# Four images instead of two in each causal stage of a small transformer stack, with another beginning and other expert stages

## The chip, the core and the metric

The kernel runs on one core of a Trainium2 chip. The metric is the time of one execution on the device, in microseconds (us). The engines are named as in the profile: PE multiplies matrices (PEld loads its weights), DVE and ACT work on vectors, POOL is the general engine, which here also issues the indirect transfers (a gather or scatter of rows by a list of indices), and SP only issues transfers. Every engine runs its own list of instructions; they meet at semaphores.

## The reference

Four images of 16 x 16 tokens with 192 channels go through six blocks, each added to its input. All layers have 12 heads of 16 channels.

```python
x = L0(x)                                # 14x14-window attention with relative positions, then a GELU FFN
x = x + L1(group_norm(x))                # full attention with relative positions
t = to_tokens(x)                         # 4 x 256 tokens
t = t + L2_attn(ln(t))                   # causal attention (called L2a below)
t = t + L2_ffn(ln(t))                    # rotary causal attention + 16 experts, 2 per token (L2f)
t = t + L3_attn(ln(t))                   # rotary causal attention + gated FFN of 768 (L3a)
t = t + L3_ffn(ln(t))                    # 8 experts, 2 per token, + 1 expert for all tokens (L3f)

# L2_ffn, the experts:
vals, idx = top_k(softmax(x2d @ w_router), 2)
for e in range(16):
    gate, up = split(x2d @ w_gate_up[e])           # 192 -> 2 x 384
    out += combine[:, e:e+1] * ((silu(gate) * up) @ w_down[e])
# L3_ffn:
shared_out = (silu(xf @ Wg_s) * (xf @ Wu_s)) @ Wd_s     # every token
top_vals, top_idx = top_k(xf @ W_router + expert_bias, 2)
routed_out = sum over the two picked experts, weighted by softmax(top_vals)
return shared_out + routed_out
```

## The kernel before, in words

The program is a row of 29 stages. A stage is a block in which every engine has its own list, and ends with a barrier of all engines (`stage`, L76; what an engine waits there shows as line L88). Within a stage the order is written out by hand with semaphores. Tokens stand as 8 tiles of 128 tokens, 2 tiles an image; `PAIR` is 2 images, `PT` 4 tiles. A `fill(n)` (L192) is n multiplications whose result nobody reads; they keep PE running while it waits for others.

- `first_loads` (L243) loads all of X and the constants `small`, and makes masks on DVE. `relative_setup` (L277) loads the weights of L0's FFN, of L1, L2a and L2f, clears the buffers of the first layer on POOL, normalises images 0 and 1 on DVE, makes position tables (`tables`) and the constant part of the keys (`K`, half on DVE, half on ACT), and fills the expert slots in HBM with zeros (`slots_in<-zeros`).
- `convolution_layers` (L924) is L0 and L1 in one stage. SP issues only small copies of maxima there (`sp_max`, L724).
- A causal layer (L2a, L2f, L3a) begins with `causal_setup` (L1573), and then does for each pair of images `causal_project` (L1449: queries, keys, values), `attend` (L1217), and after that `route` (L1692) in L2f or `feed_forward` (L1619) in L3a. `attend` is a pipeline over 24 units (image, tile, two heads): PE scores (L1268), DVE the maximum (L1395), ACT the exponent (L1356), PE the turn (L1293), DVE the copy (L1404), PE the weighing with V (L1304); some ten further steps drain it. Between its own steps DVE normalises the image that is done (`behind`).
- `sort_tokens` (L1775): DVE works out for each of 2 x 1024 picks its slot, sorted by expert in tiles of 128 slots. POOL scatters the tokens to their slots by 16 indirect transfers (`scatter`, L1857, issued at L1860), in L2f within this stage under a fill of 260. In L3f the scatter stands in the next stage.
- `experts` (L1906) runs 31 slot tiles. Per tile SP loads 128 rows (`xin`, L1933), PE turns them (L1959), multiplies with gate and up (L1969), turns the hidden values (L1978), multiplies with down (L1986), and ACT takes the result out (`y`, L2019), which SP stores (L1937). In L3f 8 of the 31 tiles are all tokens for the shared expert, run while POOL scatters; the other 23 hold the sorted picks.
- Results come back by 16 gathers (L1868): for L2f in L3a's `causal_setup`, under a fill of 240, for L3f at the end of `experts`. `combine` (L1873) weighs and adds the two picks of a token. A last stage stores the output.

## Time and profile before

| | |
|---|---|
| three runs | 1366.42, 1366.91, 1386.07 us; median 1366.91 us |
| the profiled execution | 1365.98 us, its span 1364.2 us |
| PE busy | 1206.3 us (88%), weight loads 857.8 us beside it |
| DVE, ACT, POOL busy | 580.2 us (43%), 391.8 us (29%), 85.6 us (6%) |
| fills on PE (L192) | 1346 of them, 183.7 us |
| DMA | 32147 packets, 57.27 MB, mean 42 GB/s |

PE is busy nearly everywhere, but a busy PE may be doing fills, and its granted clock differs by stage. So the time is read by stage. The windows shown below are stages, cut at their barriers; a row has the stretch and its length in us, then for PE, PEld, DVE, ACT and POOL the busy time and in brackets the number of instructions, then the mean clock that PE was granted as a share of full speed, the busy share of the 16 DMA engines, and GB/s.

### The profile page before, as it was taken

To read this page: it belongs to the slowest core of one execution; us is meant where nothing else is said; L and a number is where in the kernel's file an instruction comes from. 1 tells how busy PE (TensorE), PEld (TensorE's weight loads), DVE (VectorE), ACT (ScalarE), POOL (GpSimd) and SP (SyncE) were. 2 spreads that over 40 slices of the span, in tenths; PEclk is the share of its full clock that TensorE was granted. 3 is DMA by queue.
4 is the path that set the end of the run, shared out by engine and by line. 5 is a ranking of instruction groups with operands and counts; after the bars stand their busy time and mean duration, and the time that the engine had idled before them with its cause. 6 is when DMAs were issued, how large, how long until landed. Compare 5 with 4: busy or idle time off the path is not lost. (4 is left out here: it accounts for less than half of the span.)

```text
span 1364.2 us, 26986 instructions
## 1 busy us (share of the span) xinstructions
PE 1206.3 (88%) x10052; PEld 857.8 (63%) x10053; DVE 580.2 (43%) x1715; ACT 391.8 (29%) x939; POOL 85.6 (6%) x128
## 2 busy tenths in 40 slices
PE   0999999998987989898987999959989989889993
PEld 0677668665554767575665777746656666657772
DVE  5272244424361748485761122223753753312223
ACT  2123313323323535252420233301421521012230
POOL 2000000000000000000004000050000000040004
PEclk9999999999998999999998999989999999789996
DMA  8200000000000000660005111126400000021113
GB/s 223 73 3 3 0 2 4 1 2 2 1 2 1 1 1 1 139 209 1 1 1 142 30 49 49 40 59 156 131 1 0 1 1 1 25 71 50 49 43 107
DMA packets 32147, 57.27 MB, mean 42 GB/s; under 512 B 3557, under 2 KB 28870, under 8 KB 31018
## 3 DMA queue, kind: packets, MB, share of 16 engines
q1 hardware_dynamic: 28856, 48.47, 13.3%
q0 software_dynamic: 3072, 6.30, 1.6%
q8 instruction: 74, 1.21, 0.4%
q10 hardware_dynamic: 114, 1.04, 0.3%
q14 instruction: 31, 0.25, 0.1%
HBM read 41.83 MB, written 13.86 MB: 41 GB/s over the span
## 5 line engine op out<-in xcount | busy, mean ns | idle before, releaser
L192 PE MATMUL banks<-mask,ident 128*128 128x256 bf16 x1346 | 183.7, 294 | 36.3 <-issue 21.8
L192 PEld LDWEIGHTS banks<-mask,ident 128*128 128x128 bf16 x1346 | 138.9, 105 | 76.2 <-issue 50.4
L1969 PE MATMUL banks<-gu,sxT 96*128 x496 | 170.5, 486 | 1.1 <-ACT sxT L2005 0.7
L2031 DVE TENSOR_TENSOR h<-sg,banks 128x384 f32<-128x384 f32 x62 | 34.4, 554 | 252.5 <-ACT sg L2013 226.3
L226 PE MATMUL banks<-xT,weights 96*96 96x512 f32 (+3 forms) x288 | 132.0, 604 | 2.7 <-ACT xT L1524 1.8
L1356 ACT ACTIVATE work<-banks,nmax 128x128 f32<-128x128 f32 (+1 forms) x288 | 104.4, 417 | 97.2 <-DVE nmax L1395 97.2
L1969 PEld LDWEIGHTS banks<-gu,sxT 96*128 96x128 f32 x496 | 89.4, 190 | 51.1 <-issue 1.6
L1395 DVE TENSOR_REDUCE nmax<-banks 128x2 f32<-128x256 f32 (+1 forms) x144 | 80.0, 555 | 53.0 <-PE banks L1293 49.5
L226 PEld LDWEIGHTS banks<-xT,weights 96*96 96x96 f32 (+3 forms) x288 | 48.2, 174 | 65.5 <-issue 58.4
L1268 PE MATMUL banks<-K,Q 96*128 96x128 f32 (+1 forms) x384 | 78.5, 327 | 5.0 <-PEq L88 5.0
L702 ACT ACTIVATE work<-banks 98x1024 f32<-98x1024 f32 (+1 forms) x48 | 49.1, 1023 | 110.4 <-PE banks L569 110.4
L569 PE MATMUL banks<-Q,K 64*98 64x196 f32 (+2 forms) x960 | 71.9, 288 | 9.6 <-ACT work L702 9.5
L1404 DVE COPY work<-banks 128x256 f32<-128x256 f32 (+1 forms) x144 | 79.1, 550 | 1.0
L1986 PE MATMUL banks<-dn,ehT 128*128 x372 | 72.2, 331 | 5.6 <-issue 4.9
L569 PEld LDWEIGHTS banks<-Q,K 64*98 64x98 f32 (+1 forms) x960 | 60.8, 167 | 23.2 <-issue 22.2
L1304 PE MATMUL banks<-small,work 128*128 128x128 f32 x432 | 71.2, 274 | 0.5
L805 DVE TENSOR_REDUCE nmax<-banks 98x4 f32<-98x784 f32 (+1 forms) x48 | 52.6, 1099 | 42.8 <-PE banks L522 42.6
L2013 ACT ACTIVATE sg<-banks 128x384 f32<-128x384 f32 x62 | 30.4, 490 | 130.5 <-PE banks L1969 122.5
L1986 PEld LDWEIGHTS banks<-dn,ehT 128*128 128x128 f32 x372 | 59.7, 192 | 6.9 <-issue 6.9
L1268 PEld LDWEIGHTS banks<-K,Q 96*128 96x128 f32 x384 | 58.0, 190 | 8.7 <-issue 6.0
L1304 PEld LDWEIGHTS banks<-small,work 128*128 128x128 f32 x432 | 51.3, 141 | 8.0 <-ACT work L1356 2.2
L522 PE MATMUL banks<-K,Q 64*98 64x196 f32 (+1 forms) x384 | 47.9, 368 | 7.3 <-DVE nmax L805 7.0
(250 smaller groups left out, 1617.6 us busy)
## 6 DMA issues: line engine op xcount, KB each, us to landing
gu<-in_L2f_gu SPq DMA_DIRECT2D x1, 6912.0 KB
xin<-slots_in SPq DMA_DIRECT2D x62, 96.0 KB, 1.9
slots_out<-y SPq DMA_DIRECT2D x62, 96.0 KB
gu<-in_L3f_gu SPq DMA_DIRECT2D x1, 5184.0 KB
dn<-in_L2f_dn SPq DMA_DIRECT2D x1, 4608.0 KB
slots_in<-zeros SPq DMA_DIRECT2D x1, 2976.0 KB, 23.4
dn<-in_L3f_dn SPq DMA_DIRECT2D x1, 2592.0 KB
gu<-in_L2f_gu SPq DMA_DIRECT2D x1, 2304.0 KB
```

Of the source, the lines that this page charges most:

```text
L192: nc.tensor.matmul(env.banks[:, bank, first:first + 2 * P], env.ident16[:, :], env.mask16[:, :, :], start=True, stop=True)
L226: ins = nc.tensor.matmul(out, lhs(k, rows), rhs(k, rows), start=(k == 0), stop=(k == 1))
L569: ins = nc.tensor.matmul(self.env.banks[0:ck, 4 + hh, at:at + nq], k[r, k0:k0 + ck], q[r, q0:q0 + nq], start=True, stop=True)
L702: nc.scalar.activation(w.PT[0:ck, u % 3, :, :], self.env.banks[0:ck, 4:6, :], ACT.Exp).then_inc(self.exp_ready, 1)
L805: nc.vector.tensor_reduce(w.nmax[0:ck, b % 2, 0:2, :, g].rearrange("p t s -> p s t"), banks[0:ck, near[0]:near[0] + 2, 0:2 * keys].rearran ...
L1268: ins = nc.tensor.matmul(S(s)[r0:r0 + rn, hh, 0:lay.width(t)], lay.q(m, t, h, win), lay.k(m, t, h, win), start=(hh == 0 or kind != "causal ...
L1304: ins = nc.tensor.transpose(PTb(u)[0:ck, hh * lay.chunks(t) + c, 0:rows], w.Pr[0:rows, u % 3, hh, c * ck:(c + 1) * ck], ident[0:rows, 0:rows])
L1356: ins = nc.scalar.activation(w.Pr[0:rows, s % 3, hh, 0:lay.width(t)], S(s)[0:rows, hh, 0:lay.width(t)], ACT.Exp, bias=w.nmax[0:rows, s % 4 ...
L1395: nc.vector.tensor_reduce(w.nmax[0:rows, s % 4, :], S(s)[0:rows, :, 0:lay.width(t)], AX.X, ALU.max, negate=True).then_inc(max_ready, 1)
L1404: nc.vector.tensor_copy(w.PT[0:ck, u % 4, 0:n, 0:rows], PTb(u)[0:ck, 0:n, 0:rows]).then_inc(copied, 1)
L1969: ins = nc.tensor.matmul(banks[:, 2 + 2 * par + n, 0:EF], w.sxT[:, par, k, :], w.gu[:, bass.ds(e, 1), k, n * EF:(n + 1) * EF].rearrange("p ...
L1986: ins = nc.tensor.matmul(banks[:, 7, 0:C], w.ehT[:, par, f, :], w.dn[:, bass.ds(e, 1), f, :].rearrange("p o c -> p (o c)"), start=(f == 0) ...
```

## The change

The causal stages take all four images at once. `causal_setup` is gone; `causal_project`, `attend` (48 units instead of twice 24), `route` and `feed_forward` stand once in each layer. In `attend` the next image's normalisation follows the previous image; DVE runs three of its steps behind each unit in L2a and two elsewhere.

The beginning loads only images 0 and 1 ahead of `small`, clears buffers on POOL in this first stage, and moves the rest of `relative_setup` into `convolution_layers`. The slots get their zeros from SP in L0, between the `sp_max` copies of its first and second pair of images.

A slot row now has 193 numbers: the last is the number of the pick that the slot holds, or of a spare row. The number of an empty slot is written ahead of time as a column of 4-byte elements, with a pitch of 193 numbers (`slots<-spare_ids`). POOL scatters the first picks, changes the numbers in the source tile, and scatters the second picks, in both layers inside `sort_tokens`. In `experts` ACT's queue loads the column of numbers, and POOL stores each finished tile by an indirect transfer straight to its picks' rows (`picks_out`); four plain loads read them back. So the 16 gathers are gone. The shared expert of L3f no longer has slot tiles: PE multiplies all tokens with it in `sort_tokens`. The output is stored in four parts as the combination proceeds, and the last stage is gone. Of L2f's experts, 11 are loaded in `route` (4 in `sort_tokens` before); of L3f's 9, 8 are loaded in `feed_forward`.

```diff
 def first_loads(nc, env, d, w, w1, blob):
...
-            sp.dma_start(env.X[:], d["x"]).then_inc(loaded, 16)
+            sp.dma_start(env.X[:, 0:PT, :], d["x"][:, 0:PT, :]).then_inc(loaded, 16)
             sp.dma_start(blob[:], d["small"]).then_inc(loaded, 16)
+            sp.dma_start(*w.hot_load).then_inc(w.hot_loaded, 16)
...
+            sp.dma_start(env.X[:, PT:, :], d["x"][:, PT:, :]).then_inc(env.second_loaded, 16)
+        @block.gpsimd
+        def _(pool):
+            chain = Chain(pool, filled)
+            chain(nc.gpsimd.memset(w.xw[0:CH, :, :, :], 0.0))
...
+def empty_slots(nc, env, sp):
+    for E, n in SORTED_TILES.items():
+        slots = env.slots[E].rearrange("(t p) c -> p t c", p=P)
+        sp.dma_start(slots[:, :, 0:C], env.zeros[:, None, :].to_broadcast([P, n, C])).then_inc(env.slots_zeroed, 16)
+        sp.dma_start(slots[:, :, C:C + 1], env.spare_ids[:, 0:n, None].bitcast(F32),
+                     allow_slow_non_contiguous=True).then_inc(env.slots_zeroed, 16)
...
 def convolution_layers(nc, env, w0, w1):
...
         def _(sp):
+            second_loads(nc, env, sp, w0)
             for L in (L0, L1):
                 for ip in range(2):
                     for b in range(4):
                         L.sp_max(sp, ip, b)
+                    if L is L0 and ip == 0:
+                        empty_slots(nc, env, sp)
...
-def attend(nc, env, w, kind, ip, inner, into_x, behind_eps=None, behind_centre=False):
+def attend(nc, env, w, into_x, inner, behind_eps=None):
...
-    units = [(m, t, hp) for m in range(PAIR) for t in range(lay.tiles) for hp in range(HP)]
+    units = [(m, t, hp) for m in range(IMAGES) for t in range(2) for hp in range(HP)]
...
-def combine(nc, dve, chain, env, w, gathered, q):
-    dve.wait_ge(gathered[q], 64)
+def combine_picks(nc, env, before):
...
+            load_picks(nc, env, sp, before, gathered)
...
+            fill(nc, env, 130, 0)
...
 def sort_tokens(nc, env, w):
...
+            if w.shared:
+                pe.wait_ge(w.experts_loaded, 16 * (len(w.expert_loads) + len(w.last_loads)))
+                for ip in range(IMAGES // PAIR):
+                    for f in range(NF):
+                        if ip > 0:
+                            pe.wait_ge(shared_h, NF * (ip - 1) + f + 1)
+                        for n in range(2):
+                            at = n * EF + f * P
+                            ins = dense(nc, banks[:, 2 + n * NF + f, :], lambda k, r: w.gu[0:r, one, k, at:at + P],
+                                        lambda k, r: w.pair_xT[0:r, ip, k, :])
+                        ins.then_inc(shared_up, 1)
...
-        if not w.shared:
...
-                scatter(nc, env, w, scattered)
-                pool.wait_ge(scattered, 16 * PICKS)
+            for t in range(TILES):
+                scatter_own(nc, env, w, t, 0, first_picks[t // PT])
+            for half in range(2):
+                pool.wait_ge(first_picks[half], 16 * PT)
+                own_ids(nc, env, w, renamed, span(half * PT, PT), 1)
+                pool.wait_ge(renamed, half + 1)
+                for t in range(half * PT, half * PT + PT):
+                    scatter_own(nc, env, w, t, 1, second_picks)
+            pool.wait_ge(second_picks, 16 * TILES)
...
 def experts(nc, env, w):
...
-            def store(i, par, half):
-                sp.wait_ge(y_out, i + 2)
-                sp.dma_start(rows(env.slots_out, i), w.y[:, par, :]).then_inc(y_stored[par], 16)
-
-            pipeline(sp, SLOT_TILES, ((load, 0), (store, 5)))
+            pipeline(sp, n_tiles, ((load, 0),))
...
+                load_picks(nc, env, sp, w, gathered)
...
+            ids = w.slots_dram[:, C:C + 1].rearrange("(t p) c -> p t c", p=P)
+            nc.scalar.dma_start(w.ids[:, 0:n_tiles, None], ids, allow_slow_non_contiguous=True).then_inc(ids_loaded, 16)
...
         def _(pool):
-            if w.shared:
-                scatter(nc, env, w, scattered)
-                done = SHARED_FIRST + SORTED_TILES[E]
...
-                gather(nc, env, w, gathered)
+            pool.wait_ge(ids_loaded, 16)
+            for i in range(n_tiles):
+                pool.wait_ge(y_out, i + 2)
+                nc.gpsimd.indirect_dma_start(
+                    env.picks_out[:, :], bass.IndirectOffsetOnAxis(ap=w.ids[:, i:i + 1].bitcast(U32), axis=0),
+                    w.y[:, i % 2, :], None).then_inc(y_stored[i % 2], 16)
```

How the instructions move shows at three places. The first is SP's list at the start; a row is a line, what is issued, the target and the source with its shape, and L82 or L85 stand at a stage's end. Before:

```order
L250 DMA X<-in_x 128x8x192
L251 DMA small<-in_small 128x466
L253 DMA hot<-in_L_hot 128x784
L253 DMA fxT<-in_L_win 96x512
L85 UNCONDITIONAL_BRANCH
```

And now:

```order
L249 DMA X<-in_x 128x4x192
L250 DMA small<-in_small 128x468
L251 DMA hot<-in_L_hot 128x784
L253 DMA weights<-in_L_weights 96x2688
L253 DMA weights<-in_L_weights 1x1344
L253 DMA fxT<-in_L_win 96x512
L254 DMA X<-in_x 128x4x192
L82 UNCONDITIONAL_BRANCH
```

Half of X stands ahead of `small`, the other half behind everything that the first layer needs; L0's weights, which ACT's queue issued, are now behind `small` on SP's.

The second place is SP in `convolution_layers` now (`Q<-xn` are the copies of `sp_max`, which before stood alone in this stage, 32 in a row):

```order
L709 DMA Q<-xn 1x3x256 x8
L301 DMA slots<-zeros 128x31x192
L302 DMA slots<-spare_ids 128x31x1
L301 DMA slots<-zeros 128x23x192
L302 DMA slots<-spare_ids 128x23x1
L709 DMA Q<-xn 1x3x256 x24
```

Four transfers to the slots have come between the eighth and the ninth copy.

The third is POOL around the experts of L2f. Before, the sort's scatter, and then the gather of L3a's setup:

```order
L1860 DMA slots_in<-M,slot_index 3968x192 x16
L85 UNCONDITIONAL_BRANCH
L87 ISA
L2051 UNCONDITIONAL_BRANCH
L87 ISA
L2311 ISA
L1594 UNCONDITIONAL_BRANCH
L1868 DMA work<-slots_out,slot_index 128x192 x16
```

And now:

```order
L1867 DMA slots<-M,slot_index 3968x193 x8
L1861 COPY M<-pick_ids 128x4
L1867 DMA slots<-M,slot_index 3968x193 x4
L1861 COPY M<-pick_ids 128x4
L1867 DMA slots<-M,slot_index 3968x193 x4
```

and, in `experts`,

```order
L2054 UNCONDITIONAL_BRANCH
L2059 DMA picks_out<-y,ids 6016x192 x31
```

The 16 scatters have a wait and a copy between them, the 16 gathers have gone, and 31 indirect stores, one for each tile, have come into the experts' stage.

## Rows read from the trace of the kernel before

**Rows 1.** Windows by stage: stretch, length; PE, PEld, DVE, ACT, POOL; clock; DMA.

```profile
0.00:13.30 13.30, 0.00 (x0) 0.01 (x1) 4.55 (x7) 0.00 (x0) 0.21 (x4) 1.00 0.77 200
13.30:30.50 17.20, 0.00 (x0) 0.00 (x0) 15.42 (x42) 6.55 (x8) 7.03 (x8) 1.00 0.96 231
433.00:437.20 4.20, 3.14 (x14) 1.90 (x14) 0.00 (x0) 0.00 (x0) 1.22 (x3) 0.50 0.00 0
437.20:450.50 13.30, 11.88 (x50) 6.95 (x50) 4.04 (x6) 6.57 (x12) 0.00 (x0) 1.00 0.01 1
450.50:495.50 45.00, 43.05 (x401) 33.40 (x401) 32.80 (x96) 20.76 (x61) 0.00 (x0) 1.00 0.01 2
554.00:577.80 23.80, 21.79 (x100) 11.92 (x100) 11.24 (x20) 6.65 (x12) 1.98 (x4) 1.00 0.91 192
577.80:623.60 45.80, 42.92 (x401) 33.40 (x401) 35.64 (x116) 20.66 (x61) 0.00 (x0) 1.00 0.53 160
623.60:636.30 12.70, 9.53 (x66) 7.48 (x64) 7.43 (x40) 1.67 (x4) 0.82 (x1) 0.87 0.00 1
703.60:717.80 14.20, 10.97 (x65) 8.76 (x64) 7.43 (x40) 1.66 (x4) 0.83 (x1) 0.76 0.01 2
717.80:761.00 43.20, 34.63 (x292) 27.63 (x292) 5.55 (x22) 0.00 (x0) 15.56 (x16) 0.88 0.43 112
897.30:939.90 42.60, 32.23 (x240) 25.23 (x240) 13.05 (x54) 0.00 (x0) 17.21 (x22) 0.80 0.30 79
1008.20:1045.00 36.80, 33.82 (x140) 21.12 (x140) 10.20 (x31) 6.33 (x10) 0.00 (x0) 1.00 0.01 1
1113.40:1153.80 40.40, 37.27 (x140) 22.32 (x140) 10.21 (x31) 6.32 (x10) 0.00 (x0) 0.92 0.00 0
1153.80:1180.50 26.70, 23.58 (x168) 18.65 (x168) 13.53 (x86) 4.26 (x9) 1.65 (x2) 0.82 0.00 1
1180.50:1222.00 41.50, 32.96 (x200) 22.59 (x201) 6.88 (x26) 4.93 (x14) 15.45 (x16) 0.79 0.24 75
1344.00:1364.20 20.20, 1.77 (x6) 1.26 (x4) 5.52 (x12) 0.33 (x1) 5.82 (x6) 0.50 0.42 122
```

**Rows 2.** Timeline of DVE at the start: start us, length us, instruction, idle before.

```profile
12.04 0.23 DVE L269 CAST ident<-small 128x128 bf16<-128x128 f32 x1 [6.35 <-DMA small<-in_small]
...
15.75 2.73 DVE L110 TENSOR_SCALAR norm_a<-norm_v 128x4 int32<-128x4 int32 x1
...
23.03 3.24 DVE L920 TENSOR_SCALAR tables<-fxT,small 96x256 f32<-96x256 f32 x12
```

**Rows 3.** Timeline of ACT in L2f's first attention stage: first and last exponents.

```profile
580.03 1.74 ACT L1356 ACTIVATE work<-banks,nmax 128x128 f32<-128x128 f32 x6 [1.11 <-DVE nmax L1395]
...
613.92 0.84 ACT L1356 ACTIVATE work<-banks,nmax 128x256 f32<-128x256 f32 x2 [0.22 <-DVE nmax L1395]
```

**Rows 4.** Groups of PE (735.5 to 746.8 us) and POOL (717 to 770).

```profile
L192 PE MATMUL banks<-mask,ident 128*128 128x256 bf16 x19 | 4.7, 322 | 7.4 <-issue 7.3
...
L1860 POOL DMA_INDIRECT slots_in<-M,slot_index x16 | 15.6, 973 | 19.1 <-DVEq L1807 14.5 <-issue 4.6
```

**Rows 5.** Groups of PE in the first feed forward stage, 1008.2 to 1045 us.

```profile
L226 PE MATMUL banks<-xT,w 96*128 96x512 f32 x48 | 20.8, 594 | 0.7 <-ACT xT L1651 0.7
L1683 PE MATMUL banks<-w,work 128*128 128x192 f32 x48 | 8.0, 327 | 0.0
```

**Rows 6.** The line that takes out expert tiles; its last in L2f (ACT's timeline).

```profile
L2019 ACT ACTIVATE y<-banks x62: 330/330/331, 775.4 to 1348.5; 128x192 f32<-128x192 f32 x62
...
894.67 0.33 ACT L2019 ACTIVATE y<-banks 128x192 f32<-128x192 f32 x1 [1.61 <-PE banks L1986]
```

**Rows 7.** SP's waits and its DMA queue, 60 to 300 us.

```profile
SPq L729 <- DVE R L830: 186.0, 8, 91.5
...
q1 hardware_dynamic: 96, 0.05, 0.1%
```

**Rows 8.** The page's third part: the same queue over the whole span.

```profile
q1 hardware_dynamic: 28856, 48.47, 13.3%
```

More of the change, by code:

```diff
@@ L163, in normalise_steps @@
             chain.free(nc.vector.tensor_scalar(dst[:, t, :], src[:, t, :], s.y[:, t:t + 1], None, ALU.mult))
+        if half_normed is not None and t == PT - 1:
+            chain.wait()
+            nc.vector.sem_inc(half_normed, 1)
         yield
@@ L1018, in _ @@
         def _(act):
+            act.wait_ge(w0.hot_loaded, 16)
+            for g in range(6):
+                nc.scalar.activation(w0.K[:, g, 1, :], w0.hot[:, :], ACT.Identity, bias=w0.kpad[:, g:g + 1]).then_inc(padded, 1)
             load_function(nc, env, ACT.Exp)
@@ L1383, in _ @@
             chain = Chain(dve, steps)
-            other = env.X[:, span((1 - ip) * PT, PT), :]
-            ahead = normalise_steps(nc, chain, env.ahead_s, env.ahead, other, 1e-5, True, inner)
-            behind = None
-            both = kind == "causal" and behind_eps is not None
+            behind = iter(())
             for s in range(U + 10):
@@ L1566, in _ @@
-            if rope:
-                pe.wait_ge(bank_read, 4)
-                fill(nc, env, 18, 4)
-            else:
-                fill(nc, env, 10, 7)
-def causal_setup(nc, env, w, before=None):
+            if rope:
+                fill(nc, env, 12, 7)
+            turn(0)
+            pe.wait_ge(w.loaded, 16 * len(w.loads))
+            if biased:
+                pe.wait_ge(filled, len(w.xTs) + 1)
+            for p in range(PAIRS):
+                for i, (n, c, sw) in enumerate(products):
+                    g = NP * p + i
+                    if i == 2 * per:
+                        values(p)
+                    if i == 3 * per and p + 1 < PAIRS:
+                        turn(p + 1)
+                    if g >= 6:
+                        if rope:
+                            pe.wait_ge(bank_read, g - 5)
+                        elif g == 6:
+                            pe.wait_ge(Q_out, 6)
+                        else:
+                            pe.wait_ge(bank_read, 1)
+                    if i < 2:
+                        pe.wait_ge(xT_ready, 2 * p + 2)
+                    at = ((n * per + sw) * 2 + c) * CH
+                    dense(nc, bank(g), lambda k, r: w.wqk[0:r, k, at:at + CH], lambda k, r: w.xTs[p][0:r, k, :],
+                          w.in_rows).then_inc(product_done, 1)
@@ L1576, in causal_setup @@
+            if rope:
+                pe.wait_ge(bank_read, NP + 4)
+                fill(nc, env, 18, 7)
+            else:
+                pe.wait_ge(v_out, 2 * PAIRS)
+                fill(nc, env, 10, 1)
+def combine_picks(nc, env, before):
     with stage(nc, env.names) as (block, sem):
-        filled = sem("filled")
-        if before is not None:
-            steps, gathered = sem("steps"), [sem(f"gathered_{q}") for q in range(TILES // 2)]
+        steps, gathered = sem("steps"), [sem(f"gathered_{q}") for q in range(TILES // 2)]
@@ L1581, in _ @@
         @block.sync
         def _(sp):
-            if before is not None:
-                for q in range(TILES // 2):
-                    sp.wait_ge(gathered[q], 64)
-            start_loads(sp, w)
-            sp.wait_ge(w.loaded, 16 * len(w.loads))
+            load_picks(nc, env, sp, before, gathered)
+            for q in range(TILES // 2):
+                sp.wait_ge(gathered[q], 16)
         @block.tensor
         def _(pe):
-            fill(nc, env, 14 if before is None else 240, 0)
@@ L1630, in _ @@
             chain = Chain(dve, steps)
[L1632 removed]
+            normalise(nc, chain, env.s, xn, R, 1e-5, False, tiles=(TILES - 2, TILES))
             dve.sem_inc(normed, 1)
[L1634 removed]
+            for p in range(PAIRS):
                 for f in range(NF):
[L1636 removed]
+                    dve.wait_ge(act_done, NF * p + f + 1)
+                    if p > 0:
+                        dve.wait_ge(out_done, PT * p)
```

861 lines of the change are left out of this document (414 added, 447 removed).

## The prediction, made before the changed kernel was run

> **What bounds the kernel now.** I read the busy shares first: PE 88%, so nothing that another engine saves counts unless PE waits for it or runs fills for its sake. Then the windows by stage [rows 1], because the share hides three kinds of stages. In attention and feed forward PE is bound by its own work (42.92 of 45.8 us, 33.82 of 36.8). In sorting and combining PE is "busy" with fills while POOL and DVE set the time (240 fills in the 42.6 us of the combination). At the start and the end PE does nothing: 30.5 us and most of the last 20.2. The change touches all three. The sum is made against the profiled execution, 1365.98 us, 0.9 us under the median of the runs shown.
>
> **Start.** PE begins after the second stage, at 30.5 us [rows 1]. DVE first waits for `small` until 12.04; then it normalises until 23.03, where the tables begin, from the stage's beginning at 13.3: 9.7 us, and one of its tiny steps takes 2.73 us (with another like it, 4 us in all) while POOL clears 7.03 us of buffers beside it [rows 1, 2]. Now half of X (0.39 MB, 2 us at the 200 GB/s of this window) is not ahead of `small`, nor L0's weights (1.1 MB on the other queue, up to 5 us): `small` at 7 to 10 us, I take 8.5; barrier 1.3; normalisation 5.7, as POOL's clears now lie ahead of it. PE starts near 15.5; tables and keys run under its first products. **-15** (-12 to -17).
>
> **L2a.** Setup and two projections, 4.2 + 2 x 13.3 = 30.8 us, become one stage: PE's own 2 x 11.88 and 3 for its ends, 26.8: -4.0 (-1 to -6). Attention: a pair takes 45.8 in L2f, of which ACT waits 2.2 for its first exponent and the drain after the last takes 9.7 [rows 1, 3]. PE's own work is 42.92 less the 29 fills of the drain, at 0.134 us from the combination's 32.23 / 240: 39.0, so 78.1 for 48 units; one start 2.2, one set of fills 3.9, other gaps 0.7, and 1.3 that I allow for hand-overs between images: 86.2 for 91.6, **-5.4** (0 if each image still drains, -6.7 without hand-overs). L2a saves 1.4 less, since DVE's three normalising steps behind a unit are new there: -4.0. Together **-8.0** (-2 to -12).
>
> **L2f.** Setup and project are 23.8; the setup's 14 fills and barrier are 2.5 of it, so a second project is 21.3. Merged, 2 x 19.9 of PE (21.79 less 14 fills) and 1.1: 40.9 for 45.1, -4.2 (-2.5 to -5.5). Attention -5.4. Route: 12.7 and 14.2, the second at a clock of 0.76. Merged, the waited-for chain is one pair's, since the first pair's turn and logits run under the last image's normalisation; DVE's picks and the addition to X double. Between 12.7 (nothing added) and 12.7 + 7.43 (all of DVE's work added) I take 17.2, the middle and a little: -9.7 (-6.8 to -14). The last experts' loads now are 6.3 MB from `route` on, 28 us at 231 GB/s, under route and a sort of 43.2: covered.
>
> Sort: 16 scatters every 1.27 us end at 744; two landings and two copies inside add some 4 to 6. The stage's end, 761, is set by 260 fills, and these were starved: 19 fills in the 11.3 us from 735.5, 7.4 us idle, from nothing but "issue", while POOL issues [rows 4]. Longer issuing, longer starving: +2 (0 to +7.4). Experts: 31 tiles as before, the store moved from SP to POOL, whose 0.97 us lies far under a tile's 4. The first store waits for the numbers, 248 elements of 4 bytes on each DMA engine; third tile's result, which needs its buffer back, comes 14.4 + 8 us into the stage: cover for 20 us. I take +3 (0 to +12) for the first tiles' loads queueing behind them. **L2f: -19.3 + 5 = -14.3.**
>
> **L3a.** The combination is 42.6 long because of 240 fills at 0.80 of the clock; DVE has 13.05 us and POOL's gathers go. With 130 fills, 17.5, and the barrier: 18.6, **-24.0** (-20 to -25); the cover under that is DVE's 13.05 plus some 4 for the first plain load. Project -1, attention -5.4. Feed forward: 36.8 + 40.4, the second at clock 0.92. PE's products are 20.8 + 8.0 a pair [rows 5], 57.6 for both at full clock, plus one start, turn and end, 6.4: 64.0, -13.2 (-9 to -15). **-43.6.**
>
> **L3f.** Routes 26.7 to 19.6: DVE's 13.53 stays, one chain of turn and picks goes: -7.1 (-5 to -9). From 1180.5 to the end it is 183.7 now. After: sort 44, made of PE's 32 hit products (at most a fill's 0.134 each, 3 taken), the shared expert, which has the shapes of the feed forward (two pairs' 12 up products are its 24, likewise down: 28.8 [rows 5]), 60 fills 8, and 4 of starving (0 to 7.4 [rows 4]). Experts: L2f's 31 tiles took from 761.0 to 895.0 to the last result, and a tile is (894.67 - 775.4) / 30 = 3.98 [rows 6]; 23 tiles: 134.0 - 31.8 = 102.2. Tail: from the last result, 1348.5, to 1364.2 were 15.7; gathers (5.82 of POOL) and the shared addition go, the last indirect store must land before the read: 17.9 (13 to 20). In all 164.1: **-19.6** (-13 to -27).
>
> **The sum:** -15 - 8.0 - 14.3 - 43.6 - 7.1 - 19.6 = -107.6, so 1366.0 - 107.6 = **1258 us**. With the terms' bounds taken as independent, 1236 to 1282; all at their worst, 1313.
>
> **Rivals.**
>
> (a) *POOL's store starves PE in every tile.* If an indirect transfer itself, not straight-line code, holds back PE's instructions, the 7.4 us over the 9 issues in that window [rows 4], 0.8 us each, come back at 54 tiles: +44, 1302. Against it: the tiles run in a loop, and the starved fills are a long unrolled list; for it: the starving ends when the issuing does. 0.14.
>
> (b) *The column of 4-byte numbers is slow; slower than before.* If each number moves as a packet of its own at p us, 54 tiles x 128 / 16 = 432 of them on each engine, after zeros of 5.3 MB (23 us at 231 GB/s), must fit into the 91.5 us in which SP waits anyway [rows 7]; beyond that L0's next copies of maxima are late, and PE with them. The two loads, 248 and 184, have some 20 us of cover each. The price is 864p - 127.5 once all three are uncovered, and eats 108 us from p = 0.27 on; at 0.35, 1433 us. The rows have 0.04 us for packets of 512 bytes (0.1% of 240 us x 16 engines over 96), and 0.10 for the mean packet (13.3% of 1364.2 x 16 over 28856) [rows 7, 8]; at 0.10 only the load of L2f is uncovered, by 5 us (1263). I take 0.06, covered. The Trainium skill speaks against this part of the change: in "DMA: Bandwidth & Descriptors", section "Rules for kernel authors", a last dimension that is not contiguous becomes one descriptor per element, to be rearranged instead; under "Specifications" it wants at least 512 B for line rate, with a read-modify-write below that. No row of this kernel has a 4-byte element, so its price is open. 0.05.
>
> (c) *Merged attention is bound by DVE.* 20 normalising steps more made L2f's stage 2.84 us busier on DVE (35.64 against 32.80 [rows 1]), 0.14 each, and its length 0.8. In the merged stages steps stand behind most units, three in L2a. If the maximum, the copy and the steps, each waiting for the one before, take longer than PE's 1.63 us a unit, the 14.8 of attention are lost and some 13 more paid: 1286. Against it: DVE is busy 33 of 45 us. 0.13.
>
> **Numbers.** My forecast has 0.65, (a) 0.14, (b) 0.05, (c) 0.13, something better than its range 0.03. The range 1232 to 1296 holds nearly all of the forecast and (c), leaving out (a), (b) and the better tail: 8 in 10. About 2% (27 us) is what a measurement of this kernel can tell from no change; 1339 is that line, and only (b), or (a) with the worst bounds, passes it: faster 0.93, same 0.04, slower 0.03.
>
> **What would show it.** In the new profile: PE's first product near 15.5 us; attention stages of 85 to 88 us with PE busy over 90%; a combination of 18 to 19 us; an L3f sort of 40 to 48 us; experts at 4.0 us a tile, with no idle "issue" on PE in the loop (a); SP's copies in L0 not later than DVE's maxima, and POOL's first store before the third tile (b); in attention PE idle for DVE's maximum (c). The forecast is wrong if the stages merged here spend their saved ends on waits within, or if the expert loop is slower than 4.1 us a tile.

## The result, and the profile after

Ten runs of the changed kernel have a median of 1264.71 us (1256.25 to 1271.62), ten of the kernel before beside them 1371.8 us (1366.14 to 1389.63). The ratio is 0.9215, 95% interval 0.9173 to 0.9257: about 107 us faster, inside the forecast range of 1232 to 1296 us. The profiled execution took 1255.84 us, its span is 1254.0 us; against the profile before, 1364.2, that is -110.2 us. Below, a median is of all runs of an experiment, and a ratio leaves out runs over 1.5% above the fastest of their kernel.

First the windows by stage of the changed kernel, cut at its barriers; columns as in [rows 1].

```profile
8.80:424.00 415.20, 378.23 (x4718) 266.48 (x4718) 167.70 (x494) 121.37 (x210) 7.36 (x32) 0.99 0.16 27
424.00:455.20 31.20, 27.54 (x90) 14.47 (x90) 12.84 (x36) 13.51 (x24) 1.83 (x4) 0.84 0.00 1
455.20:544.30 89.10, 82.38 (x773) 64.21 (x773) 68.10 (x212) 41.20 (x121) 0.00 (x0) 1.00 0.01 1
544.30:584.60 40.30, 36.56 (x142) 18.43 (x142) 26.72 (x72) 13.29 (x24) 0.14 (x1) 1.00 0.62 191
584.60:669.90 85.30, 81.94 (x773) 64.26 (x773) 62.97 (x176) 41.20 (x121) 0.00 (x0) 1.00 0.01 2
669.90:684.10 14.20, 12.15 (x76) 10.15 (x76) 9.86 (x52) 2.93 (x6) 3.07 (x2) 0.76 1.03 224
684.10:722.40 38.30, 31.73 (x292) 27.68 (x292) 5.55 (x22) 0.00 (x0) 16.00 (x18) 0.93 0.62 152
722.40:864.20 141.80, 131.87 (x603) 93.89 (x603) 31.78 (x62) 44.45 (x126) 29.82 (x31) 0.97 0.16 43
864.20:884.50 20.30, 17.23 (x130) 14.10 (x130) 12.92 (x54) 0.00 (x0) 0.00 (x0) 0.84 0.26 79
884.50:929.00 44.50, 42.11 (x142) 22.03 (x142) 28.88 (x78) 14.36 (x24) 1.31 (x3) 0.89 0.34 113
929.00:1014.30 85.30, 81.93 (x773) 64.25 (x773) 62.97 (x176) 42.33 (x122) 0.00 (x0) 1.00 0.01 2
1014.30:1078.40 64.10, 62.09 (x234) 37.85 (x234) 16.71 (x42) 11.06 (x18) 0.00 (x0) 1.00 0.35 74
1078.40:1095.20 16.80, 15.57 (x128) 13.30 (x128) 10.26 (x67) 3.85 (x7) 1.66 (x2) 0.92 0.00 1
1095.20:1135.70 40.50, 39.01 (x188) 25.06 (x188) 10.32 (x30) 5.07 (x8) 15.88 (x18) 0.91 0.12 40
1135.70:1254.00 118.30, 97.52 (x451) 69.32 (x451) 29.58 (x62) 27.93 (x93) 22.13 (x23) 0.94 0.21 59
```

Each of these stands against the stages before that did the same work, [rows 1] and the windows of the same trace for the second pair; a cut can be off by half a microsecond:

| stretch | before us | after us | change | forecast |
|---|---|---|---|---|
| start, L0 and L1 (to the barrier after L1) | 433.0 | 424.0 | -9.0 | -15 |
| L2a: setup and projections | 31.0 | 31.2 | +0.2 | -4.0 |
| L2a: attention | 90.0 | 89.1 | -0.9 | -4.0 |
| L2f: setup and projections | 45.2 | 40.3 | -4.9 | -4.2 |
| L2f: attention | 91.7 | 85.3 | -6.4 | -5.4 |
| L2f: routing | 26.9 | 14.2 | -12.7 | -9.7 |
| L2f: sort | 43.2 | 38.3 | -4.9 | +2 |
| L2f: experts | 136.3 | 141.8 | +5.5 | +3 |
| L3a: combination | 42.6 | 20.3 | -22.3 | -24.0 |
| L3a: projections | 45.1 | 44.5 | -0.6 | -1 |
| L3a: attention | 91.6 | 85.3 | -6.3 | -5.4 |
| L3a: feed forward | 77.2 | 64.1 | -13.1 | -13.2 |
| L3f: routing | 26.7 | 16.8 | -9.9 | -7.1 |
| L3f: sort to the end | 183.7 | 158.8 | -24.9 | -19.6 |
| sum | 1364.2 | 1254.0 | -110.2 | -107.6 |

The reader sees three things. The large terms held: combination, feed forward, attention in L2f and L3a, the end. Three small ones at the front failed, together 13.3 us short (start 6, L2a 7.3 of 8), and L2f's experts and L3a's combination fell 2.5 and 1.7 short. Others came out better and hid that: routing 5.8, L2f's sort 6.9, L3f's end 5.3. That these cancel is luck: a total that is right to 3 us is no proof of its terms.

Rivals (a) and (b) are decided by few rows. The first is in ACT's timeline of the changed kernel: the first result of L2f's expert loop, the one 28 tiles later, and the last.

```profile
738.51 0.33 ACT L2021 ACTIVATE y<-banks 128x192 f32<-128x192 f32 x1 [0.81 <-PE banks L1988]
...
853.30 0.33 ACT L2021 ACTIVATE y<-banks 128x192 f32<-128x192 f32 x1 [0.81 <-PE banks L1988]
...
857.71 0.33 ACT L2021 ACTIVATE y<-banks 128x192 f32<-128x192 f32 x1 [1.52 <-PE banks L1988]
```

The second is the DMA view of the same kernel from 722 to 760 us: the queue of the 4-byte reads (packets, MB, share of 16 engines) and the issue of the read (size, us to landing).

```profile
q10 hardware_dynamic: 3984, 0.02, 6.4%
...
ids<-slots ACTq DMA_DIRECT2D x1, 15.5 KB, 4.9
```

From the first result to the last the 30 steps take (857.71 - 738.51) / 30 = 3.97 us each; the kernel before had 3.98 by the same count [rows 6]. (From the first to the 29th it is 4.10, as the pipeline's last steps are short.) PE's only wait without a releaser between the first and the last result is the same in both kernels, first now, then before:

```profile
PE banks L1988 <- issue: 0.4, 1, 0.4
```

```profile
PE banks L1986 <- issue: 0.4, 1, 0.4
```

So POOL's stores starve nothing in the loop. The column's 3968 numbers do go one by one: the queue shows 3984 packets, 0.02 MB in all. That agrees with the Trainium skill, which has one descriptor per element for such a column in "DMA: Bandwidth & Descriptors", "Rules for kernel authors". But 6.4% of 38 us on 16 engines over 3984 is 0.01 us each, and the whole read landed in 4.9 us, a quarter of its cover. Rival (b) needed 0.27. The two columns written in L0 landed 22.3 and 18.7 us after their issue at 93.05 and 110.86, and SP's next copy of maxima comes at 189.28: they were covered too.

### The profile page after: what moved, and what is told of

Read it like the earlier page. It is cut to its first block and busy times, and to the rows that moved or that the text cites. A ratio compares the mean times of both kernels' runs of the same rounds, so it can differ in the third digit from the quotient of the medians.

```text
span 1254.0 us, 25120 instructions
## 1 busy us (share of the span) xinstructions
PE 1137.9 (91%) x9513; PEld 805.5 (64%) x9514; DVE 563.4 (45%) x1647; ACT 382.5 (31%) x904; POOL 104.9 (8%) x143
## 5 line engine op out<-in xcount | busy, mean ns | idle before, releaser
L1971 PE MATMUL banks<-gu,sxT 96*128 x432 | 148.5, 486 | 1.1 <-ACT sxT L2007 1.1
L225 PE MATMUL banks<-xT,weights 96*96 96x512 f32 (+3 forms) x256 | 127.7, 646 | 5.3 <-ACT xT L1456 4.3
L192 PE MATMUL banks<-mask,ident 128*128 128x256 bf16 x863 | 110.2, 287 | 20.6 <-PEq L85 12.3
L2035 DVE TENSOR_TENSOR h<-sg,banks 128x384 f32<-128x384 f32 x54 | 29.9, 554 | 211.8 <-ACT sg L2015 211.8
L192 PEld LDWEIGHTS banks<-mask,ident 128*128 128x128 bf16 x863 | 87.4, 103 | 39.6 <-issue 23.8
L1971 PEld LDWEIGHTS banks<-gu,sxT 96*128 96x128 f32 x432 | 77.8, 190 | 44.7 <-issue 1.6
L785 DVE TENSOR_REDUCE nmax<-banks 98x4 f32<-98x784 f32 (+1 forms) x48 | 52.6, 1099 | 42.8 <-PE banks L502 42.6
L2059 POOL DMA_INDIRECT picks_out<-y,ids x54 | 51.9, 962 | 206.2 <-ACT y L2021 206.2
L1988 PE MATMUL banks<-dn,ehT 128*128 x324 | 62.0, 327 | 2.1 <-ACT y L2021 1.2
L1988 PEld LDWEIGHTS banks<-dn,ehT 128*128 128x128 f32 x324 | 51.3, 190 | 3.2 <-issue 3.2
L502 PEld LDWEIGHTS banks<-K,Q 64*98 64x98 f32 (+1 forms) x384 | 32.5, 174 | 16.2 <-issue 13.2
## 6 DMA issues: line engine op xcount, KB each, us to landing
dn<-in_L2f_dn SPq DMA_DIRECT2D x1, 4608.0 KB, 26.9
gu<-in_L2f_gu SPq DMA_DIRECT2D x1, 2880.0 KB, 16.3
dn<-in_L3f_dn SPq DMA_DIRECT2D x1, 2592.0 KB, 16.3
```

What stands on the lines that cost most here:

```text
L192: nc.tensor.matmul(env.banks[:, bank, first:first + 2 * P], env.ident16[:, :], env.mask16[:, :, :], start=True, stop=True)
L225: ins = nc.tensor.matmul(out, lhs(k, rows), rhs(k, rows), start=(k == 0), stop=(k == 1))
L502: ins = nc.tensor.matmul(banks[0:ck, near[hh], t * keys:(t + 1) * keys], q[r, t * ck:(t + 1) * ck], k[r, 0:keys], start=True, stop=True)
L785: nc.vector.tensor_reduce(w.nmax[0:ck, b % 2, 0:2, :, g].rearrange("p t s -> p s t"), banks[0:ck, near[0]:near[0] + 2, 0:2 * keys].rearran ...
L1971: ins = nc.tensor.matmul(banks[:, 2 + 2 * par + n, 0:EF], w.sxT[:, par, k, :], w.gu[:, bass.ds(e, 1), k, n * EF:(n + 1) * EF].rearrange("p ...
L1988: ins = nc.tensor.matmul(banks[:, 7, 0:C], w.ehT[:, par, f, :], w.dn[:, bass.ds(e, 1), f, :].rearrange("p o c -> p (o c)"), start=(f == 0) ...
```

## The experiments

Stages repeat from profile to profile within about 1.5 us, except L0 and L1 together and the L2a projection, which share the clock's falls: L0 and L1 took 402.5 us in the profile before at a granted clock of 1.00, and 416.7 and 423.4 (clock 0.96 and 0.94) in two kernels below whose code for them is the same. So each experiment is read in the stage that it edits.

### Merged attention, undone twice

```diff
-    units = [(m, t, hp) for m in range(IMAGES) ...
+    units = [(m, t, hp) for m in range(count) ...      # images first .. first + count - 1
...
-                attend(nc, env, w, ...)
+                for first in (0, PAIR):
+                    attend(nc, env, w, ..., first, PAIR)
```

> The changed kernel with each attention stage cut into two stages of two images again, everything else merged as in the change. Theory: the gain of merging is one start and one drain for each layer: L2f and L3a go from 85.3 us back to about 91.6 (6.3 each), L2a from 89.1 to 90 (0.9, since DVE's three steps behind a unit eat it): +13.5 us in all, ratio about 1.011 against the changed kernel. Rival: the images hand over as well across a barrier as within a stage, and the gain has another origin (clock, the moved normalisation): +3 to +5 us, a barrier and a start for each layer.

Four runs: median 1293.69 us, ratio to the kernel before 0.9404 (0.9341 to 0.9467). The windows of L2f's and L3a's stages were 48.7 + 46.3 and 48.7 + 47.0 us, of L2a's 52.6 + 48.2: 10 to 12 us a layer, more than expected. The cut left the second image's normalisation at the end of the first stage, with nothing beside it. So a second cut begins the second stage with those steps instead:

```diff
             behind = iter(())
+            if first and into_x:
+                behind = normalise_steps(...)     # of image first - 1, in the second stage
+            elif first:
+                behind = normalise_steps(...)     # of image first - 1, in the second stage
```

> The changed kernel with attention cut into two stages of two images as before, but the second image's normalisation now stands in the second stage instead of at the end of the first, where it was exposed. The first cut cost 10 to 12 us a layer instead of 6.3 (L2f 48.6 + 46.4 where the kernel before had 45.8 twice). Theory: those 3 to 4 us were the exposed normalisation, and merging itself is worth a start and a drain: L2f and L3a come to 91 to 93 us for both stages, L2a to 90 to 93. Rival: the cut itself costs what the first one did, 95 us and more.

Windows of its six attention stages, L2a, L2f, L3a:

```profile
462.70:509.30 46.60, 43.01 (x401) 33.41 (x401) 32.92 (x90) 20.76 (x61) 0.00 (x0) 1.00 0.01 1
509.30:557.00 47.70, 43.48 (x401) 33.29 (x401) 36.48 (x122) 20.90 (x61) 0.00 (x0) 1.00 0.01 1
597.00:642.00 45.00, 43.06 (x401) 33.40 (x401) 31.04 (x78) 20.77 (x61) 0.00 (x0) 1.00 0.00 1
642.00:687.10 45.10, 43.08 (x401) 33.35 (x401) 33.16 (x98) 20.89 (x61) 0.00 (x0) 1.00 0.01 1
942.60:987.70 45.10, 42.99 (x401) 33.38 (x401) 31.04 (x78) 21.88 (x62) 0.00 (x0) 1.00 0.01 1
987.70:1032.80 45.10, 43.07 (x401) 33.34 (x401) 33.16 (x98) 20.90 (x61) 0.00 (x0) 1.00 0.01 1
```

90.1 and 90.2 us for L2f and L3a, slightly under the expected 91 to 93: merging itself is worth 4.9 us a layer (one run, read by stage). PE has the same 43.0 us in each half; two halves hold 86.1 of PE where the merged stage holds 81.9, which is the second set of drain fills. L2a has 94.3, over its 90 to 93, and 5.2 more than merged; the kernel before needed 90.0. So in L2a merging gained 5 as well, and something else in the change took 4 of it back. PE's waits in the changed kernel's L2a attention point to the image's end:

```profile
PE banks L1255 <- ACT Os L1297: 2.1, 2, 1.0
PE banks L1264 <- DVE On L1335: 1.5, 2, 1.1
PE banks L1224 <- DVE work L1328: 1.0, 2, 0.6
```

In L2f's these rows have 0.5, 0.3 and 0.4. It is where DVE's steps stand, and not their number alone: the first of the two split stages has 90 instructions on DVE, the kernel before 96, and it still took 46.6 us instead of 45.0. The next kernel tries one explanation:

```diff
-                for _ in range(3 if into_x else 2):
+                for _ in range(2):
```

> The changed kernel with two of DVE's normalising steps behind a unit in L2a's attention instead of three. L2a's stage takes 89.1 us where L2f's takes 85.3, with DVE busy 68.1 against 63.0 and PE 82.4 against 81.9. Theory: three steps make DVE late for a unit whose reduction and copy are long, so with two the stage falls to 86 to 87.5 us. Rival: what costs is the number of steps (36 for an image, those left over run at the image's end, before its sum is added): then two behind a unit leave more for the end, and it stays at 88.5 to 91.

L2a's attention took 89.3 us (DVE 68.47): no change, the theory of the third step is wrong. PE's wait for `Os` at the image's end grew from 2.1 to 3.7 us, while those for `On` and the copy fell to 0.3 and 0.5, as the rival has it: fewer steps behind a unit leave more for the end. Which order of DVE's steps would save the 4 us was not tried.

### The combination: how much was the fill

```diff
-            fill(nc, env, 14 if before is None else 240, 0)
+            fill(nc, env, 14 if before is None else 130, 0)
```

> The kernel before with one number changed: 130 fills instead of 240 in the stage that gathers and combines the picks of L2f. Theory: the fills alone set that stage's end, so it goes from 42.6 us to what the 16 gathers and DVE need, some 30 to 31 us (the last gather lands near 920, DVE ends at 927): -12 us of the 21.8 that the change saved there; the rest came from the gathers being gone. Rival: the fills stand in for something else that waits, or the next stage pays the clock back: PE idles before the barrier, its clock falls to half, and the first projection takes 22.1 + 3 to 4 us; then -8 us net.

Four runs: median 1357.16 us, ratio 0.9876 (0.9847 to 0.9905). The combination and the projection behind it, in that order:

```profile
909.70:939.90 30.20, 20.24 (x130) 14.27 (x130) 13.03 (x54) 0.00 (x0) 17.28 (x22) 0.72 0.41 109
939.90:962.50 22.60, 20.95 (x86) 11.46 (x86) 11.24 (x20) 7.12 (x12) 0.82 (x1) 1.00 1.10 236
```

42.6 us became 30.2, and the projection is no longer, 22.6 at a clock of 1.00. So 12.4 of the change's 22.3 us there were one number that could have been set in the kernel before; the other 9.9 came with the gathers' going. The gathers also starve the fills. PE's wait without a releaser in the kernel before, 897.3 to 939.9 us, is longer than in the sort, and with 130 fills it is still 9.3:

```profile
PE banks L192 <- issue: 9.5, 10, 1.7
```

### The sort: what starved the fills

```diff
     for a in range(PICKS):
+        if a == PICKS // 2 and not w.shared:
+            nc.gpsimd.wait_ge(scattered, 16 * a)
         nc.gpsimd.indirect_dma_start(
```

> The kernel before with one wait added: in L2f's sort POOL waits after 8 of its 16 scatters until these have landed. In the changed kernel, which has such a wait, the 260 fills beside the scatter ran with 0.4 us of idle time, where before 7.4 us were lost from the tenth scatter on. Theory A (a long run of indirect issues without a pause starves PE): the idle time falls under 2 us, the stage from 43.2 to 36 to 38 us. Theory B (every indirect issue starves PE, or the instructions of just this place are late): the idle time stays at 6 to 8 us and the stage at 43 us or more, as POOL also ends 3 to 8 us later.

The window of this kernel's sort:

```profile
740.10:773.50 33.40, 30.59 (x292) 26.61 (x292) 5.54 (x22) 0.00 (x0) 15.62 (x16) 1.00 0.56 145
```

PE's waits in that window (line, what was waited for: us in total, times, longest), the row without a releaser:

```profile
PE banks L192 <- issue: 1.5, 4, 0.5
```

43.2 us became 33.4 with a wait *added*: theory A, and more than it said, as the clock no longer fell either (1.00 instead of 0.88). It was one run, 1377.31 us in all, longer than the kernel before although this stage is 9.8 us shorter, as its L0 and L1 took the 423.4 us named above. Not each indirect issue starves PE, but a long run of them without a pause. The changed kernel has such a pause by accident, since POOL must not rename its source before the first picks have landed; it lasts 8.0 us, while 6.5 MB of weights are under way. The next kernel, which moves 2.9 MB of these behind the first picks, was to shorten it:

```diff
+        x.last_loads = [(x.gu[:, early:early + 6], ...)]
+        x.sort_loads = [(x.gu[:, early + 6:], ...)]
...
+                    sp.wait_ge(first_picks[half], 16 * PT)
+                for dst, src in w.sort_loads:
+                    sp.dma_start(dst, src).then_inc(w.experts_loaded, 16)
```

> The changed kernel with the slots' transfers in 14 pieces (as run before) and with 5 of the 11 late experts of L2f (2.9 MB) loaded only after the first picks have landed in the sort, instead of in the routing stage. In the changed kernel POOL waits 8.0 us there for the first picks, issued 9 to 18 us earlier, while 6.3 MB of weights are under way; where the kernel before had the same pause without such a load in the queues ahead of it, the sort took 33.3 us. Theory: the weights delay the landing, so the wait falls to 1 to 3 us and the sort from 38.3 to 34 to 35 us, where its 260 fills end; experts not later. With the pieces (-5) about 9 us under the changed kernel, ratio to the kernel before 0.914 to 0.919. Rival: the weights now collide with the second picks or come too late for the first tile: the wait moves, and sort and experts together stay at 179 to 181 us.

Six runs: median 1265.46 us, ratio 0.9126 (0.905 to 0.9201). It also has the transfers cut into pieces that are told under L0 below. The window of its sort:

```profile
691.20:736.40 45.20, 37.21 (x292) 29.15 (x292) 5.54 (x22) 0.00 (x0) 16.02 (x18) 0.81 0.52 134
```

PE's waits in that window, the row without a releaser:

```profile
PE banks L192 <- issue: 6.2, 9, 1.1
```

POOL's timeline there, from the eighth scatter over its renaming to the ninth:

```profile
706.71 0.96 POOL L1877 DMA_INDIRECT slots<-M,slot_index  x1 [0.31 <-issue]
707.67 0.20 POOL L1871 COPY M<-pick_ids 128x4 int32<-128x4 int32 x1
708.15 0.98 POOL L1877 DMA_INDIRECT slots<-M,slot_index  x1 [0.28 <-issue]
```

The weights did delay the landing: the wait is gone, even under the expected 1 to 3 us. And with it the pause: the 16 scatters run through again, the fills lose 6.2 us from the eighth on, run at a mean clock of 0.81, and the sort takes 45.2 us, 6.9 more than the changed kernel's. Two edits in opposite directions, one in each kernel, agree. The second moves weights as well, but PE's losses begin at 707.26 us and SP issues these weights only at 709.23. In the combination of the kernel before, the losses begin during the eighth of 16 gathers. And in the changed kernel's L3f sort, where POOL also runs 16 scatters with only its copies between, PE has no wait without a releaser: there it works on products of 512 columns, not on short fills. That a pause removes the losses is shown; through what the run holds PE's short instructions back is not.

### L0: PE's gap beside the zeros

```diff
     for E, n in SORTED_TILES.items():
...
-        sp.dma_start(slots[:, :, C:C + 1], env.spare_ids[:, 0:n, None].bitcast(F32), ...)
...
-            nc.scalar.dma_start(w.ids[:, 0:n_tiles, None], ids, ...)
```

> The changed kernel without the column of 4-byte numbers: neither written to the empty slots in L0 nor read in the experts, whose finished tiles go to fixed rows instead (so the results of the picks land elsewhere). Theory: the transfers to the slots in L0 keep PE's instructions waiting, since PE has a gap of 2.0 us without any releaser at 107.9 us and then runs 6.8 us at half clock; if the numbers do this, the gap and the half clock go, L0 and L1 end 5 us earlier (the stage's 415.2 us become 410), and the whole is 1249 to 1251 us by the profile. Rival: the zeros alone (5.3 MB) do it: gap and stage stay within 1 us. For the experts: the read lands in 4.9 us and has some 20 us of cover, so the stage of L2f stays at 141 us; if the read delays the first tiles, it falls by 2 to 4 us.

One run, 1251.3 us, without the numbers (so the picks' results land elsewhere). PE's gap in L0 stayed, 2.3 us, and L0 and L1 took 413.2 us (415.2): the rival, the zeros alone suffice. The experts of L2f took 141.3 us against 141.8: the read of the numbers costs nothing, as the first of two readings said. Next the same transfers, cut:

```diff
-        sp.dma_start(slots[:, :, 0:C], ...)
+        for lo in range(0, n, 4):
+            ...                                  # zeros and numbers of 4 tiles
+            sp.wait_ge(env.slots_zeroed, done)
```

> The changed kernel with the transfers to the empty slots in L0 cut into 14 pieces of 4 tiles, zeros and numbers, each waited for before the next. In the runs so far PE has one gap without a releaser of 2.0 to 2.6 us between 107 and 110 us wherever these transfers stand in L0 (with the numbers or without), and none in the kernel before. Theory: a deep queue of transfers holds back the fetch of PE's instructions; with short pieces the gap falls under 0.5 us, and L0 and L1, counted at full clock (length less half of the time at half clock), go from 410 to 407 us. Rival: it is the place in PE's program, or the traffic itself: the gap stays over 1.5 us, or several small ones take its place.

The window of L0 and L1 in the kernel with pieces:

```profile
8.80:416.90 408.10, 373.04 (x4718) 263.51 (x4718) 167.55 (x494) 121.26 (x210) 7.33 (x32) 1.00 0.12 28
```

PE's timeline in the changed kernel, around its gap in L0:

```profile
106.99 0.89 PE L568 MATMUL banks<-work,V 98*17 98x196 f32 x18
109.90 0.67 PE L568 MATMUL banks<-work,V 98*17 98x28 f32 x46 [2.02 <-issue]
```

The queues of the same kernel from 99 to 107 us (packets, MB, share of 16 engines):

```profile
q1 hardware_dynamic: 3229, 1.57, 116.7%
q14 instruction: 2, 0.02, 1.1%
```

And from 107 to 109 us:

```profile
q1 hardware_dynamic: 1864, 0.03, 179.5%
q8 instruction: 1, 0.02, 4.2%
```

With pieces PE has no gap without a releaser in L0 and L1 at all, and these take 408.1 us. In all eight profiles with the deep transfers the gap is there, in front of the same group of products, 0.4 to 2.6 us long (0.4 in the repeat below); in the three profiles with the transfers of the kernel before and the three with pieces there is none. So the deep transfers cause the gap. A likely way is PE's instructions: the instruction queue q8 moved nothing from 99 to 107 us, while plain transfers of queue q1 filled the 16 engines; one packet of 0.02 MB came on q8 between 107 and 109, and PE went on at 109.90. With pieces a packet of q8 came between 99 and 102. That q8 is PE's is read from these times alone. The Trainium skill says in "Runtime: NRT & Kernel Launch", "Instruction fetch mechanics", that the crossing into the next 16 KiB of instructions is mostly hidden. If the late packet is such a crossing, that did not hold here behind 5.3 MB. In seven of the eight, all but the one with the shortest gap, the clock fell to half just behind it. But the gap is not what decides the clock. Two of the three kernels with the transfers of the kernel before fell to half from about 108 to 115 us with no gap, and the two later kernels with pieces and no gap took 421.5 us (clock 0.96) and 416.2 us (0.98) for the same two layers. Beside the repeat below, whose clock did not fall, the 408.1 us are only 1.0 less. The gap's cause is shown, 0.4 to 2.6 us; that of the half clock is not.

### The clock at the seams

```diff
+                if N is None:
+                    fill(nc, env, 4, 0)          # also 7, 5 and, after the last product, 10
                 L.pe_turn_outputs(pe, ip, 1, 0)
```

> The changed kernel with 26 fills at the end of L1, in the gaps in which PE waits for others (0.5, 0.9 and 0.7 us, and 2.2 at the barrier). The L2a projection takes 31.2 us where I had 26.8: its first eight products run at half clock (7.04 us instead of 3.68), where before 14 fills of the setup took that half clock. Theory: the clock falls because PE idles before the barrier; with fills there the first products take 3.7 us and the stage 27 to 28.5 us, L0 and L1 no longer than before. Rival: the fall comes whatever PE does there, or moves by the fills' own time: the stage stays at 31 us or loses less than 1.

```diff
-            fill(nc, env, 130, 0)
+            fill(nc, env, 152, 0)
```

> The changed kernel with 152 fills instead of 130 in the combination of L2f's picks. PE's fills end at 881.9 us, the barrier comes at 884.5, and the clock is at half from 884.2 to 894.4, under the L3a projection's first products (9.04 us for 16, where at full clock it was 7.11). Theory: filled up to the barrier, the clock holds, the projection goes from 44.5 to 41 to 42.5 us, and the combination, bound by DVE, stays at 20.2. Rival: the clock falls all the same, and nothing changes; or the fills become the end of the stage: 20.2 to 21.5.

The window of the L2a projection with fills ahead of it:

```profile
425.10:456.20 31.10, 27.54 (x90) 14.46 (x90) 12.84 (x36) 13.49 (x24) 1.83 (x4) 0.84 0.00 1
```

PE's timeline there, the first products:

```profile
427.77 7.04 PE L225 MATMUL banks<-xT,weights 96*96 96x512 f32 x8 [0.82 <-ACT xT L1464]
```

The window of L3a's projection in the kernel with 152 fills:

```profile
886.20:931.40 45.20, 40.13 (x142) 21.01 (x142) 28.69 (x78) 14.35 (x24) 1.31 (x3) 0.96 0.35 112
```

PE's timeline there, the first products and the wait behind them:

```profile
890.77 7.08 PE L225 MATMUL banks<-xT,weights 96*96 96x512 f32 x16 [1.00 <-ACT xT L1456]
...
906.08 1.76 PE L200 MATMUL banks<-small,xn 128*96 128x128 f32 x8 [2.20 <-ACT V L1466]
```

In L2a the fills filled most of the gaps (1.25 of 2.15 us stayed at the barrier) and changed nothing: 31.1 us, the eight products still 7.04. What makes the clock fall there stays open; in profiles where it fell for a shorter time the same stage took 27.7 and 28.8 us. In L3a the theory's first half came true, 16 products in 7.08 us instead of 9.04; its second did not. PE now waits 2.2 us for ACT, whose heads wait for DVE's rotation, which stands behind the second pair's normalisation; the clock fell behind that wait instead (0.76 from 905 to 912 us). The stage took 45.2 us instead of 44.5. A merged projection is not PE's alone. These two kernels ran once each, 1259.93 and 1258.06 us.

### Once more, and the fills up to the barrier

> The changed kernel once more, beside the one with late loads on the same chip: a ratio of 0.918 to 0.926 to the kernel before. Outside L0 and L1 every stage should repeat within 1.5 us, while L0 and L1 together move by up to some 15 us with the time that their clock is at half (0 us in the profile before, 10.2 us in that of the changed kernel, 6.8 to 44 us in other profiles).

Six runs of the changed kernel again: median 1254.17 us, ratio 0.9123 (0.9049 to 0.9196). The sort took 37.9, the experts 141.7, L2a's attention 89.0 us, as before; L0 and L1 409.1 at a clock of 1.00, 6.1 less. The last kernel has the pieces and more fills in the sort:

```diff
-            fill(nc, env, 60 if w.shared else 260, 7)
+            fill(nc, env, 60 if w.shared else 296, 7)
```

> The changed kernel with the slots' transfers in pieces, as run before, and 296 fills instead of 260 in L2f's sort. There PE's fills end some 5 us before POOL's last scatter has landed, the clock falls to half at the barrier for 6.8 us in every profile of the changed kernel, and the experts' first result comes 16.1 us into their stage where before, at full clock, it took 14.4. Theory: filled up to the barrier the clock holds there and the experts' stage goes from 141.3 to 139 to 140 us, the sort stays at 38 to 39; with the pieces 4 to 7 us under the changed kernel by stages, ratio to the kernel before 0.908 to 0.920, not to be told from the changed kernel's by the runs alone. Rival: the fills are starved by POOL's issues or become the stage's end: sort 40 to 43, no gain.

Six runs: median 1257.98 us, ratio 0.9152 (0.9115 to 0.9188), not to be told from the changed kernel's. The windows of its sort and of its experts:

```profile
683.30:723.10 39.80, 36.40 (x328) 31.13 (x328) 5.55 (x22) 0.00 (x0) 15.96 (x18) 0.96 0.66 159
723.10:866.50 143.40, 132.07 (x603) 93.76 (x603) 31.78 (x62) 44.33 (x126) 29.71 (x31) 0.98 0.16 43
```

The fills became the sort's end (+1.5), and the experts took 143.4 instead of 141.8. The clock did hold at the barrier, but fell from 730 to 734 us (0.61), under the first tiles. The rival was right that nothing is gained, and no version here with right results is clear of the changed kernel.

## Why the prediction was right or wrong, step by step

- **Start** (-15, measured -9.0). The step itself was right: PE's first product came at 14.56 us (15.5), 16.3 earlier than before (30.88), and with pieces the barrier after L1 came at 416.9, 16.1 earlier. What I left out is that the zeros, which had stood where PE was idle anyway, now run beside PE in L0. I had asked whether they fit into SP's pause, and they do; I had not asked whom else they hold up. L0 and L1 lost 7.3 us from the first product on: 2.0 are the gap, and some 10 us at half clock make about 5 more, for which no run shows the cause.
- **L2a, projection** (-4.0, +0.2). The term was sized at full clock. The granted clock of this stage is 0.84, the eight products took 7.04 us instead of 3.68, and PE waited 1.65 us for ACT. The old setup's 14 fills ran at 0.50 [rows 1]: that half clock had cost fills, now it costs products.
- **L2a, attention** (-4.0, -0.9). Near rival (c) in one layer of three, but not by its mechanism: PE has no wait for DVE's maximum there, it waits at the images' ends. I charged 1.4 us for DVE's new steps; by the split stages 4 were lost. L2f and L3a, whose stages had such steps before, gave 6.4 and 6.3.
- **L2f, routing** (-9.7, -12.7): mis-sized. I took the middle between 12.7 and 20.1 for what is added; 1.5 was. DVE's work did not double: it is 9.86 us, not twice 7.43.
- **L2f, sort** (+2, -4.9): the sign was wrong. I read [rows 4] as POOL's issuing starving PE, and so more issuing as more starving. It is the uninterrupted run, and the change interrupts it; 0.4 us of PE were lost instead of 7.4. I had the wait for the landing in the sum, but as a cost; that it breaks the run I had not seen, so the gain here is luck.
- **L2f, experts** (+3, +5.5). Neither numbers nor first tiles were late; the last result came at 857.71, 6.5 us ahead of the window's end, where before 2.6 were left [rows 1, 6]. The end now waits for POOL's issue (858.32), the landing of an indirect store (2.3 us), and POOL's drain at the barrier (2.58 us from 860.8). The first result came 16.1 us into the stage (14.4); the stage began at half clock (0.50 to 726 us), which the stage before did not.
- **L3a** (-43.6, -42.3 with projections): feed forward was right; attention gave 0.9 more, the projections 0.4 less, the combination 1.7 less. The combination is not bound by its 130 fills, as I had it, which end at 881.9: DVE begins at 869.81, when the plain load has come (I took 4 us, it took 5.6), and ends at about 884. That 12.4 us of the combination were the fill alone I had as a number (240 fills, 42.6 us) and not as an edit by itself.
- **L3f** (-26.7, -34.8). The experts' 23 tiles took 101.9 us to the last result (102.2); the sort with the shared expert 40.5 (44), as its long products were not starved (4 were allowed for that); the tail 16.4 (17.9). Routing 16.8 (19.6): DVE's 13.53 us, which I kept, became 10.26.
- **Rivals**: (a) did not happen, 3.97 us a tile against 3.98. Its price was too low: the profile has 7 issues in the window of [rows 4], not 9, so 1.1 us each and 1315 us. (b) did not happen, 0.01 us a number. Its constant is wrong too: 68.5 us and two covers of 20 make 108.5, not 127.5, so it would have eaten the gain from 0.25 us on. (c) did not happen as written; a loss of about its kind came in L2a alone.

## What to carry to other kernels

Merging stages pays one set of fills and one start for each seam (4.9 us here), but look at what DVE has to do at the seam: in L2a, where the change gave DVE new steps, 4 us of the gain were lost. A count of fills is a stage's length; before crediting a rebuilt stage, ask what its fill number alone would give (12.4 of 22.3 us). A transfer is not free because its issuer waits anyway: a deep one stopped PE for up to 2.6 us, the same bytes in pieces did not. And a run of indirect transfers wants a pause where PE runs short instructions beside it.

## What was not expected of the hardware

- A pause after 8 of 16 back-to-back indirect transfers made a stage 9.8 us shorter (43.2 to 33.4), and a kernel that lost such a pause had this stage 6.9 longer (38.3 to 45.2). Sixteen gathers in a row cost PE's fills 9.5 us.
- PE stood still for 0.4 to 2.6 us beside 5.3 MB of plain transfers, probably for its instructions, and not at all when these were cut into pieces, each waited for.
- Granted clock at half fell on L0 and L1 for a time that differs from profile to profile of the same code, which took 402.5, 416.7 and 423.4 us. What decides it stays open.
